# Skip connections of a state-space mixer: added by TensorE into PSUM and copied out by ScalarE, in place of sums on VectorE

**Profile.** How to read it: one execution, slowest core, us unless ns; L and a number is a source line. 1 busy time by engine, 2 the same in 40 slices (tenths; PEclk the granted TensorE clock), 3 DMA queues, 4 the chain that set the end, 5 groups by cost and what they waited for, 6 DMA issues and landing times. The chain is left out here.

```text
span 4060.8 us, 52981 instructions
## 1 busy us (share of the span) xinstructions
PE 3569.2 (88%) x12520; PEld 1269.3 (31%) x12520; DVE 3308.2 (81%) x5083; ACT 2381.5 (59%) x3655; POOL 2394.2 (59%) x1611
## 2 busy tenths in 40 slices
PE   6788888888788888888887899999999969999998
PEld 2222222222222222222222333333333324444444
DVE  6999999999999899999993588888888846566565
ACT  4767666766667567766662467766767723333333
POOL 3887888878888788878882122222222235444444
PEclk8999989888889889998897899999999979999999
DMA  4111211021111121011111212112112123222331
GB/s 152 63 48 47 67 65 63 32 68 63 63 50 44 68 68 63 29 65 63 64 56 51 71 60 62 46 51 63 46 51 63 51 70 116 90 89 90 102 119 53
DMA packets 146862, 268.71 MB, mean 66 GB/s; under 512 B 16550, under 2 KB 39966, under 8 KB 146238
## 3 DMA queue, kind: packets, MB, share of 16 engines
q1 hardware_dynamic: 146622, 266.59, 20.1%
HBM read 226.23 MB, written 38.34 MB: 65 GB/s over the span
## 5 line engine op out<-in xcount | busy, mean ns | idle before, releaser
L1093 POOL TENSOR_TENSOR state<-state,c_rep 128x1024 f32<-128x1024 f32 x512 | 1198.9, 2355 | 315.1 <-DVE state L939 299.2
L939 DVE TENSOR_TENSOR_SCAN state<-decay,p_drive 128x1024 f32<-128x1024 f32 x512 | 1170.8, 2287 | 60.0 <-DVE p_drive L931 17.3
L1829 DVE TENSOR_REDUCE row_max<-p_scores 128x1 f32<-128x512 f32 x1088 | 695.9, 682 | 202.7 <-PE p_scores L1544 177.6
L748 ACT ACTIVATE decay<-dt_rep,a_neg 128x511 f32<-128x511 f32 x1030 | 673.4, 712 | 83.7 <-DVE state L939 82.1
L1707 ACT ACTIVATE probs_T<-p_scores_T 128x512 f32<-128x512 f32 x1024 | 560.7, 597 | 252.5 <-PE p_scores_T L1568 232.2
L931 DVE TENSOR_TENSOR p_drive<-dtu_rep,p_b 128x1024 f32<-128x1024 f32 x512 | 627.6, 1226 | 62.7 <-issue 15.8
L492 PE MATMUL p_y<-state,w 128*32 128x512 f32 x2064 | 608.8, 672 | 43.0 <-DVE u L910 43.0
L2603 POOL TENSOR_TENSOR gated<-gated,route_rep 128x512 f32<-128x512 f32 x256 | 325.3, 1276 | 305.0 <-ACT gated L2345 298.5
L1544 PE MATMUL p_scores<-k_stack,q_stack 72*128 72x512 bf16 x1088 | 431.5, 401 | 32.5 <-DVE row_max L1829 24.2
L767 ACT ACTIVATE ffn_raw<-p_ffn,w 128x512 f32<-128x512 f32 x208 | 142.2, 684 | 518.2 <-PE p_ffn L552 249.7
L1568 PE MATMUL p_scores_T<-q_stack,k_stack 75*128 75x512 bf16 x1024 | 409.3, 400 | 14.9 <-ACT probs_T L1707 11.8
(11 more groups left out here) (231 smaller groups left out, 4563.0 us busy)
## 6 DMA issues: line engine op xcount, KB each, us to landing
route_rep<-route_scratch SPq DMA_DIRECT2D x256, 256.0 KB, 4.9
c_rep<-c_scratch SPq DMA_DIRECT2D x136, 256.0 KB, 3.1
dt_rep<-dt_scratch SPq DMA_DIRECT2D x130, 256.0 KB, 3.1
dtu_rep<-dt_scratch SPq DMA_DIRECT2D x130, 256.0 KB, 3.0
k_stack<-q_k_scratch SPq DMA_DIRECT2D x216, 96.0 KB
q_stack<-q_k_scratch SPq DMA_DIRECT2D x216, 96.0 KB
dt_scratch<-dt_dtu SPq DMA_DIRECT2D x34, 512.0 KB, 3.8
q_k_scratch<-q_k_parts SPq DMA_DIRECT2D x36, 384.0 KB, 2.9
```

What stands on the lines that cost most here:

```text
L748: nc.scalar.activation(dA[:, i % RA, 1:], dt_rep[:, k % 2, i % 2, 1:], ACT.Exp, scale=a_neg[:, i:i + 1]).then_inc(decayed.sem, 1)
L939: nc.vector.tensor_tensor_scan(flat(pair(hs, j)), flat(pair(dA, j)), flat(p_dr[:, :, :]), 0.0, ALU.mult, ALU.add).then_inc(scanned.sem, 1)
L1093: nc.gpsimd.tensor_tensor(pair(hs, j), pair(hs, j), crep[:, j % NG0, :].unsqueeze(1).broadcast_to([P, 2, T]), ALU.mult)\
L1829: nc.vector.tensor_reduce(mx[:, j, h:h + 1], p_s[i % 3][:, :], AX.X, ALU.max).then_inc(maxed.sem, 1)
```

**Starting point.**

| what | value |
|---|---|
| time, median of 3 | 4054.76 us (4050.65 to 4069.74) |
| the profiled execution, its own time | 4062.62 us |
| its span | 4060.8 us |
| VectorE busy, whole span | 3308.2 us (81%) |
| TensorE matmul busy, whole span | 3569.2 us (88%) |
| ScalarE busy, whole span | 2381.5 us (59%) |
| GpSimd busy, whole span | 2394.2 us (59%) |
| from 400 to 1200 us, inside the loop of the first layer: VectorE, TensorE, GpSimd, ScalarE busy | 746.57, 674.61, 666.86, 538.50 of 800 us |
| granted TensorE clock in that stretch | 0.90 of full speed |
| `mix_stats` sum of one sequence to that two sequences later | 999.6 to 1259.0 us |

**Reference program.**

```python
def mixer(x, ...):                       # x is the normalized residual
    xn = rmsnorm(x, norm_w)
    u, z = split(xn @ in_proj_w.T)       # 256 channels each
    u = silu(causal_depthwise_conv(u) + conv_b)
    dt, Bm, Cm = split(u @ x_proj_w.T)
    dt = softplus(dt @ dt_proj_w.T + dt_proj_b)
    # per token: h = exp(dt * A) * h + dt * Bm * u ;  y = sum over 32 states of h * Cm
    y = selective_scan(u, dt, A, Bm, Cm) + u * D_param     # skip connection 1
    out = (y * silu(z)) @ out_proj_w.T
    return x + out                                         # skip connection 2

x = x + layernorm(mixer(layernorm(x)))
x = x + layernorm(ffn(layernorm(x)))
...                                      # second layer: attention and experts
```

**Patch.**

`y + u * D` is formed in PSUM: after the last of the eight gathers of a quarter of the channels, a matmul with a diagonal of `D_param` (`w_skip`, built once) adds `u`. `x + out` is formed in the same way, by a matmul with the identity over the normalized residual `mo`. ScalarE then copies both results out, at the slots 40 and 8 (`p_y`) and 14 (`p_pre`) of its own program; VectorE keeps the statistics at slot 15. The diff:

```diff
...
     a_neg = sb_early("a_neg", [P, NT])
     w_taps = sb_early("w_taps", [P, TAPS, DI])
     w_z = sb_early("w_z", [P, DI])
+    w_skip = sb("w_skip", [P, NH, P])
     pick_b = sb_early("pick_b0", [P, NG0, P], BF16)
 
     st = sb("ln_stats", [P, 4, TJ, 6])
...
     scanned = signal("vector", "scanned", NP)
     weighed = signal("gpsimd", "weighed", NP)
     gathered = signal("tensor", "gathered", NP, LAG)
-    y_read = signal("vector", "y_read", NH, 1)
+    y_read = signal("scalar", "y_read", NH, 1)
     y_done = signal("gpsimd", "y_done", NH, 1)
     out_done = signal("tensor", "out_done", 1, 1)
-    mo_read = signal("vector", "mo_read", 1, 1)
+    mo_read = signal("scalar", "mo_read", 1, 1)
     mo_stats = signal("vector", "mo_stats", 2, 2)
     mo_var = signal("gpsimd", "mo_var", 4, 4)
     mo_added = signal("gpsimd", "mo_added", 1, 1)
...
             nc.tensor.matmul(p_b[j % 2][:, :], pick_b[:, j % NG0, :], bsp[:, b, :], start=True, stop=True)\
                 .then_inc(b_spread.sem, 1)
 
-        def gather_y(s, j):
+        def gather_y(s, b, j):
 
             g, q = j % BP, j // BP % 2
             if j % HP == 0:
...
             for k in range(2):
                 at = DL * (2 * q + k)
                 last = nc.tensor.matmul(p_y[at:at + DL, :], W("gather"), hs[:, (2 * j + k) % RH, :],
-                                        start=(g == 0), stop=(g == NG0 - 1))
+                                        start=(g == 0), stop=False)
+            if g == NG0 - 1:
+
+                for k in range(2):
+                    at = DL * (2 * q + k)
+                    last = nc.tensor.matmul(p_y[at:at + DL, :], w_skip[:, j // HP, at:at + DL],
+                                            u[:, b, j // HP, :], start=False, stop=True)
             last.then_inc(gathered.sem, 1)
 
         def project_out(s, b, part, last_step):
...
                     pe.wait_ge(uz_read.sem, uz_read.at(s + 1))
                 else:
                     pe.wait_ge(a_copied.sem, a_copied.at(s + 2))
+                pe.wait_ge(h_norm.sem, h_norm.at(s))
             wo = W("out_w", NH, D)
             for j in range(2 * part, 2 * part + 2):
                 for hh in range(NH):
                     last = nc.tensor.matmul(p_a[:, j * D:(j + 1) * D], z[:, b, hh, j * P:(j + 1) * P],
-                                            wo[:, hh, :], start=(hh == 0), stop=(hh == NH - 1))
+                                            wo[:, hh, :], start=(hh == 0), stop=False)
+
+                last = nc.tensor.matmul(p_a[:, j * D:(j + 1) * D], ident, mo[:, j, :], start=False, stop=True)
             if part == 1:
                 last.then_inc(out_done.sem, 1)
 
...
 
         def mix_end(s, b, at, last_step=False):
             if at in (0, 2, 4, 6):
-                gather_y(s, NP - LAG + at // 2)
+                gather_y(s, b, NP - LAG + at // 2)
             if at in (12, 13):
                 project_out(s, b, at - 12, last_step)
 
...
                 for j in range(NP):
                     spread_b(*ahead(s, b, j + 2, NP))
                     if j >= LAG:
-                        gather_y(s, j - LAG)
+                        gather_y(s, b, j - LAG)
                     for at in (2 * j, 2 * j + 1):
                         mix_end(s - 1, 1 - b, at)
                         feed_end(s - 2, at)
...
             act.wait_ge(sp_rest.sem, sp_rest.at(s + 1))
             hold(act)
             scale_rows(lambda j: mo[:, j, :], lambda j: Xj(s, j), rx[:, b, :], bx[:, b, :]).then_inc(h_norm.sem, 1)
+
+        def read_half(s, b, hh):
+            act.wait_ge(gathered.sem, gathered.at(s, HP * (hh + 1)))
+            act.wait_ge(y_done.sem, y_done.at(s, hh))
+            nc.scalar.activation(u[:, b, hh, :], p_y[:, :], ACT.Copy).then_inc(y_read.sem, 1)
+
+        def read_mixed(s):
+            act.wait_ge(out_done.sem, out_done.at(s))
+            nc.scalar.activation(mo[:, :, :], p_a[:, :].rearrange("p (j d) -> p j d", j=TJ), ACT.Copy)\
+                .then_inc(mo_read.sem, 1)
 
         def copy_turned(s):
             act.wait_ge(a_turned.sem, a_turned.at(s))
...
             if at == 22:
                 f_out(s)
 
+        def mix_end(s, b, at):
+            if at == 8:
+                read_half(s, b, 1)
+            if at == 14:
+                read_mixed(s)
+
         for at in range(NT):
             prepare(0, 0, at)
         for j in range(LEADP):
...
                 for j in range(NP):
                     decay(*ahead(s, b, j + LEADP, NP))
                     for at in (2 * j, 2 * j + 1):
+                        if at == 40:
+                            read_half(s, b, 0)
+                        mix_end(s - 1, 1 - b, at)
                         feed_end(s - 2, at)
                         prepare(s + 1, 1 - b, at)
                         if at == 23:
...
                         feed(s - 1, at)
         yield
         for at in range(NT):
+            mix_end(NB - 1, 1, at)
             feed_end(NB - 2, at)
             feed(NB - 1, at)
             yield
...
                 last = nc.vector.scalar_tensor_tensor(out=w_taps[:, k, :], in0=S("in_w")[:, 0:DI],
                                                       scalar=W("norm_w"), in1=cw[:, k, :],
                                                       op0=ALU.mult, op1=ALU.mult)
+            for hh in range(NH):
+                nc.vector.tensor_scalar(w_skip[:, hh, :], ident, W("d_skip")[:, hh:hh + 1], None, ALU.mult)
             nc.vector.tensor_scalar(w_z[:, :], S("in_w")[:, DI:], W("norm_w"), None, ALU.mult)\
                 .then_inc(setup_vec, 1)
             nc.vector.tensor_copy(pick_b[:, :, :], S("pick_b", NG0, P)).then_inc(setup_vec, 1)
...
             dve.wait_ge(u_silu.sem, u_silu.at(0))
             nc.vector.tensor_tensor(dd[:, 1, :, :], dd[:, 0, :, :], u[:, 0, :, :], ALU.mult).then_inc(du_done.sem, 1)
 
-        def read_half(s, b, hh):
-
-            dve.wait_ge(gathered.sem, gathered.at(s, HP * (hh + 1)))
-            dve.wait_ge(y_done.sem, y_done.at(s, hh))
-            nc.vector.scalar_tensor_tensor(out=u[:, b, hh, :], in0=u[:, b, hh, :], scalar=W("d_skip")[:, hh:hh + 1],
-                                           in1=p_y[:, :], op0=ALU.mult, op1=ALU.add).then_inc(y_read.sem, 1)
-
         def mix_stats(s, b):
-            dve.wait_ge(out_done.sem, out_done.at(s))
-            dve.wait_ge(h_norm.sem, h_norm.at(s))
-            nc.vector.tensor_tensor(mo[:, :, :], mo[:, :, :], p_a[:, :].rearrange("p (j d) -> p j d", j=TJ),
-                                    ALU.add).then_inc(mo_read.sem, 1)
             dve.wait_ge(mo_read.sem, mo_read.at(s))
             stats(s, 0, lambda j: mo[:, j, :], mo_stats)
 
...
                 f_out_stats(s)
 
         def mix_end(s, b, at):
-            if at == 8:
-                read_half(s, b, 1)
             if at == 15:
                 mix_stats(s, b)
 
...
                     drive(s, b, j)
                     scan(s, j)
                     for at in (2 * j, 2 * j + 1):
-                        if at == 40:
-                            read_half(s, b, 0)
                         mix_end(s - 1, 1 - b, at)
                         feed_end(s - 2, at)
                         prepare(s + 1, 1 - b, at)
```

**Estimate beforehand.** It took VectorE as the limit of the first layer's loop: 1.9 us gained at the halves less 0.4 us lost at the statistics, 1.5 us net per sequence, times 16 is 24 us, giving 4031 us, range 4012 to 4054.

**Outcome.** Run time went up by 1.2%.

| kernel | median us | ratio to before, 95% interval |
|---|---|---|
| before | 4055.36 (4050.65 to 4069.74) | 1 |
| after | 4105.76 (4101.56 to 4116.97) | 1.0125 [1.0108, 1.0142] |

The change made the kernel 50 us slower. In the profiled executions VectorE's first drive of the first layer starts at 59.0 us and its last at 2133.5 us before, at 60.2 and 2179.9 us after: 2074.5 us against 2119.7 us. So 45.2 us of the loss lie in the loop of the first layer, 2.8 us for each of 16 sequences. This elapsed time, the "loop time" from here on, leaves out what follows the loop, which took 1913 to 1935 us in the eight profiled kernels though none of them differs there. It comes from one execution of each kernel, and that one can lie off the median: 11 us above it for the kernel after (4116.97 us), 7 us above it for the kernel before.

A forecast was written before the change was run, and what follows sets the result against it.

The forecast's parts named there:

- The sums leave VectorE, about 47 us with their waits: First layer's loop: removing 31 sums of p_y and 16 of p_pre saves 47 us at the very best, about 2.9 per sequence.
- The read of `p_y` is off VectorE's path, since TensorE and ScalarE mostly wait for VectorE: At the two halves: added work does not delay VectorE, as decays run three pairs ahead; 1.9 us gained per sequence.
- TensorE mostly waits for VectorE: First layer's loop: TensorE has room, so the matmuls added for p_y stay off VectorE's path.
- Two skip matmuls for each half cost 1.05 us: Before each read of p_y: two skip matmuls per half cost what the two matmuls of a gather cost, 1.05 us.
- The statistics start 0.9 us later, and some half of that comes back from TensorE: After the projection: statistics start at about 1260.7, 0.9 us later; TensorE's earlier release leaves 0.4 us lost per sequence.
- The prices: Between projection and statistics: four identity matmuls cost 1.03 us and a ScalarE copy of 128x512 out of PSUM 0.59 us.
- ScalarE hands decays over late: At the scans: ScalarE, held by two new waits for TensorE, could lose 3 us per sequence, giving 4079 us; slower 0.10.
- the expected gain: First layer's loop: 1.5 us net per sequence, times 16 is 24 us; faster by over 0.5% given 0.54.

**Why the prediction was wrong.**

It forecast 4031 us from 4055 us; the kernel took 4106 us. **The main cause of the loss is the place of one ScalarE copy.** The copy of the first half of `p_y` stood at slot 40 of ScalarE's program behind a full queue; TensorE was held 5.6 us per sequence for it (67.3 us in 12, where it had waited 35.1 us for VectorE's reads) and came late with a matmul of the feed-forward. VectorE waited for that matmul before its gate product of the feed-forward, 2.67 us per sequence, 43 us in 16. With that copy alone moved to slot 36 the wait was gone and the ratio to the kernel before fell from 1.0125 to 1.0013.

- *The sums leave VectorE, about 47 us with their waits.* The sums are gone, 2.13 us per sequence, but one term was mis-sized. The 7.4 us of waits before the sums of `p_y`, counted as 0.5 us in each of 16 sequences, were a single wait after 2000 us; from 400 to 2000 us there was none. The two halves could give 1.45 us per sequence, not 1.9 us. VectorE was the limit of this loop before, but with two new waits it is busy 1437 of 1600 us instead of 1491.
- *The read of `p_y` is off VectorE's path, since TensorE and ScalarE mostly wait for VectorE.* This is the step that failed. It holds on average only: ScalarE is busy 67% of the loop, but 33.14 of the 34 us that end at the copy, and before the change it was already busy 30.30 of the 32 us up to the same place. In the sequence read, `p_y` was complete at 1070.88 us and the copy began at 1077.50. In the kernel before VectorE read `p_y` 2.20 us after the start of the scan that precedes it; ScalarE read it 5.12 us after the start of the same scan. `p_y` is one buffer, so the delay went to TensorE at once, and by way of the feed-forward back to VectorE, in a line that the diff doesn't touch.
- *TensorE mostly waits for VectorE.* It does, on average; not at this point, where it waited for ScalarE. After the 5.39 us wait it ran at half clock: the granted clock was 0.50 from 1078 to 1084 us, the lower of its two levels (1.2 of 2.4 GHz), and the four parts of a gather took 1.92 us instead of the 1.05 us at full clock. In the kernel before, after a wait of 2.62 us, it was 0.52 and 0.62 in the two stretches from 1054 to 1058 us, and 1.00 again from 1058 us. The low clock alone did not make the loss: with the copy moved to slot 36 it fell to 0.74 and 0.50 from 1056 to 1060 us, and VectorE did not wait at the gate product. The Trainium skill, "TensorE: Matmul & The Clock Gate", section "What's actually happening", says that a gate sets TensorE's clock by how busy the engine has been, with idleness taking it to 1.2 GHz; the trace agrees.
- *Two skip matmuls for each half cost 1.05 us.* There are two for each quarter, so four for each half: their parts took 49.3 us in 12 sequences, 4.1 us each, where the prediction had 2.1 us. The pair of the first quarter stands in the middle of a half; only the pair of the last one, 1.03 us, stands right before the read.
- *The statistics start 0.9 us later, and some half of that comes back from TensorE.* The prices were near: the identity matmuls cost 0.90 us, the copy 0.60 us. What was mis-sized is the start. The skip matmuls of the second half (1.03 us) lie in TensorE's queue ahead of the projection, while VectorE, freed of its sum, arrives earlier; the projection began 1.77 us after the start of the last scan instead of 0.32 us. From the end of that scan to the statistics it was 0.97 us in the step read before the change, 0.4 us more were allowed for, and it came to 3.22 us. With VectorE doing all reads, so that only TensorE's work was added, this place alone cost 1.42 us per sequence, and the kernel took 4087 us. With the skip matmuls left out of the changed kernel, the wait before the statistics fell from 2.97 to 1.83 us per sequence.
- *ScalarE hands decays over late.* This was named as the strongest way to a loss. It didn't happen: the scans' waits for decays fell from 6.4 to 2.1 us. The loss came through TensorE's queue.

The account per sequence, of the 12 between 400 and 2000 us: +2.62 us at the gate product (32.0 us of waits against 0.6 us), +2.55 us around the statistics (35.6 us against 5.0 us), -2.13 us of sums, -0.51 us in front of scans and drives (81.9 us in 386 pairs against 90.1 us in 395, 32 pairs per sequence): +2.5 us of the 2.8 us measured. With the copy moved, the loop of the first layer took 2069.8 us against 2074.5 us, 0.29 us less per sequence, in one execution of each kernel. The wait around the statistics that is left, 2.58 us against 0.42 us, takes back the 2.13 us of the sums. So the expected gain isn't there even with the queue in order, and the medians show none either (ratio 1.0013 [0.9998, 1.0027]). Whether some other order gives it was not tried.

A copy out of PSUM was no bargain for VectorE: 0.667 us against 0.722 us for the sum. The Trainium skill, "VectorE: DVE Perf Modes", section on the TRN2 errata, has for PSUM to SBUF a fixed part and one cycle per element on both engines (120 + 512 cycles at 0.96 GHz, 172 + 512 at 1.2 GHz); an estimate from that page is 0.66 us on VectorE and 0.57 us on ScalarE. The traces have 0.667 us (VectorE) and 0.589 us (ScalarE), and agree within 4%.

**What to carry to other kernels.**

Before work moves to an engine "with room", read the windows just before the place where it will stand, not the average: an engine busy 67% on average was 97% busy in those 34 us, and the trace before the change showed 95% there. A read that frees a single PSUM buffer belongs ahead of whatever its new engine can do later; the place in the queue was worth 45 us here (35 us with only the reads of `p_y` moved), against 33 us for all the sums that were moved. And when the matmuls that replace a sum stand ahead of another result in TensorE's queue, the engine that was freed arrives earlier and waits for it.

**What the runs showed of the hardware.**

TensorE's clock was lower in the kernels with fewer matmuls. In the changed kernel without its skip matmuls the granted clock was at the lower level in a stretch of three successive sequences (0.50, 0.50 and 0.51) where the changed kernel itself had the full one (1.00 in all three). Two of these stretches without skip matmuls (us; busy and count of PE, PEld, DVE, ACT, POOL; granted clock, DMA share, GB/s):

```profile
1048.00:1054.00 6.00, 5.22 (x9) 0.68 (x9) 5.70 (x4) 5.81 (x8) 5.73 (x5) 0.50 0.17 59
1181.00:1187.00 6.00, 4.92 (x9) 0.64 (x9) 5.70 (x4) 5.96 (x9) 5.54 (x5) 0.50 0.27 87
```

and of the changed kernel:

```profile
1048.00:1054.00 6.00, 4.79 (x13) 1.12 (x13) 5.61 (x5) 5.97 (x10) 5.73 (x5) 1.00 0.12 44
1181.00:1187.00 6.00, 4.45 (x13) 0.83 (x11) 5.70 (x4) 5.96 (x9) 5.54 (x5) 1.00 0.26 87
```

The matmul that stands there, of `u` with a stationary operand of 8 columns, shows it in every kernel: its parts took 590 ns on average in the changed kernel and 591 ns with its copy moved or with VectorE's copies, 649 and 765 ns with skip matmuls only, but 991 ns in the kernel before and 1047 ns in both other kernels without skip matmuls.

In the kernel without skip matmuls this projection of 3.57 us (four parts at the lower clock) then made ScalarE wait 2.23 us for a matmul of the feed-forward, where it had waited for no more than 0.64 us in that stretch. ScalarE's later work was that much later, the copy of the first half started 7.18 us after the start of its scan, and TensorE waited 7.46 us instead of 5.39 us. The mean clock of the whole span was 0.914 against 0.931. So the trace has the saved microsecond lost again by way of the clock; no run shows this chain by itself. What set the clock low just there was not isolated either. TensorE had waited 2.43 us for VectorE shortly before, where it waited 1.59 us in the changed kernel, and 1.03 us of skip matmuls less had come before that wait.
